# Layer 0's rows of a two-layer cross-head convolution as 128x128 products, with the crossed half of x copied within SBUF

## What was changed

In rows0 each product becomes one 128x128 matmul with 128 moving columns in place of four quadrant matmuls with 64. X and Y become one tensor XY with four regions (X: 0 and 1; Y: 2 and 3). For the moving operand the second half of each partition's columns has to stand in the other 64 partitions: two DMAs for each chunk copy it from X's region 1 into Y's second region (`CROSSED`), which is read there by the matmuls and later overwritten by the evacuation. The other steps keep their quadrants, with the regions renumbered. Loads are 4 ahead, and each is issued after the copy of an earlier chunk. The pieces of x that lie together in a partition become 2 KB where they were 4 KB, for loads and stores. The weights of rows0 are twice as wide, so a batch takes 8 masked copies for each half of the batch; orders, slots of W and the places of the spreads and makes change with it, and the warm-up matmuls go from 6 to 4.

```diff
-IN_FLIGHT = 2
+REGIONS = 2
+AHEAD = 4
-WARM_UP = 6
+WARM_UP = 4
...
-        X = sb("X", [P, PAIRS, COLS, PAIR])
-        Y = sb("Y", [P, 2, PAIRS, SIDE, PAIR])
+        XY = sb("XY", [P, 2 * REGIONS, PAIRS, SIDE, PAIR])
...
+        X = XY[:, 0:REGIONS]
+        Y = XY[:, REGIONS:]
+        CROSSED = XY[:, 2 * REGIONS - 1]
...
                 def load_x(j):
-                    if j >= IN_FLIGHT:
-                        sp.wait_ge(x_loaded[j - IN_FLIGHT], DMA)
-                    sp.dma_start(X[:, CHUNK2 * j:CHUNK2 * (j + 1)].rearrange("q a s c -> q (a s c)"), x[j]
+                    sp.dma_start(X[:, :, CHUNK2 * j:CHUNK2 * (j + 1)].rearrange("q r a s c -> q r (a s c)"), x[j]
                                  ).then_inc(x_loaded[j], DMA)
+                def cross_x(j):
+                    at = slice(CHUNK2 * j, CHUNK2 * (j + 1))
+                    sp.wait_ge(x_loaded[j], DMA)
+                    for half in range(2):
+                        here, there = slice(HALF * half, HALF * (half + 1)), slice(HALF * (1 - half), HALF * (2 - half))
+                        sp.dma_start(CROSSED[there, at].rearrange("q a s c -> q (a s c)"),
+                                     X[here, 1, at].rearrange("q a s c -> q (a s c)")).then_inc(x_crossed[j], DMA)
...
+                for j in range(2, AHEAD):
                     load_x(j)
...
+                for j in range(CHUNKS):
+                    cross_x(j)
+                    if j + AHEAD < CHUNKS:
+                        load_x(j + AHEAD)
+                    if j == 2:
+                        sp.dma_start(F[:, 1].rearrange("q f p k n -> q (f p k n)"), col_factors[1]
+                                     ).then_inc(factors_loaded[1], DMA)
+                    if j == 6:
+                        sp.dma_start(RF[:, 1], row_factors[1]).then_inc(row_factors_loaded[1], DMA)
...
                 for n in range(FILLS):
                     add("columns0", n)
-                    if n == 0:
+                    if n == 3:
                         spread_columns("columns1", 2)
-                    if n == 1:
+                    if n == 5:
                         spread_columns("columns1", 3)
...
+                def fill_rows0(n):
+
+                    if n in (0, 2):
+                        pe.wait_ge(act_spread, GROUPS_HALF * (1 + n // 2))
+                        pe.wait_ge(dve_spread, GROUPS_HALF * (1 + n // 2))
+                    weights = weights_for("rows0", n)
+                    banks = PS[:, banks_of(("rows0", n)):].rearrange("q a (r s c) -> q a r s c", r=REGIONS, c=PAIR)
                     for v in range(NEAR):
                         a, c = divmod(v, PAIR)
-                        pair = CHUNK2 * n + a
+                        last = nc.tensor.matmul(banks[:, a, :, :, c], weights[:, (NEAR * n + v) % BATCH],
+                                                XY[:, 0::2 * REGIONS - 1, CHUNK2 * n + a, :, c], start=True, stop=True)
+                    last.then_inc(full, 1)
...
                 for n in range(FILLS):
                     pe.wait_ge(x_loaded[n], DMA)
-                    if n == 2:
-                        wait_spread(pe, ("rows0", 1))
-                    fill_rows("rows0", n)
+                    pe.wait_ge(x_crossed[n], 2 * DMA)
+                    fill_rows0(n)
```

More of the change, by code:

```diff
@@ L55 @@
 DVE_FILLS = [f for f in FILL_ORDER if f[0] in ("columns0", "rows1")]
-MAKES = (("rows0", 0), ("rows0", 1), ("columns0", 0), ("rows0", 2), ("columns1", 0), ("rows0", 3), ("columns0", 1),
+MAKES = (("rows0", 0), ("rows0", 1), ("rows0", 2), ("columns0", 0), ("rows0", 3), ("columns0", 1), ("columns1", 0),
          ("columns1", 1), ("rows1", 0), ("rows1", 1), ("rows1", 2), ("rows1", 3))
[L59 to L67, removed]
+COL_MAKES = (("columns0", 0), ("columns0", 1), ("columns1", 0), ("columns1", 1))
+SLOT_OF = {"columns0": 0, "columns1": BATCHES, "rows1": 0}
+ACT_SPREADS = {("rows0", 0): 8, ("rows0", 1): 8, ("columns0", 0): 2, ("rows0", 3): 8, ("columns0", 1): 2,
+               ("columns0", 2): 2, ("columns0", 3): 2, ("columns1", 0): 2, ("columns1", 1): 2, ("columns1", 2): 2,
+               ("columns1", 3): 2, ("rows1", 0): 4, ("rows1", 1): 4, ("rows1", 2): 4, ("rows1", 3): 4}
+DVE_SPREADS = {("rows0", 0): 8, ("rows0", 1): 8, ("rows0", 2): 8, ("columns0", 0): 2, ("columns0", 1): 2,
+               ("rows0", 3): 8, ("columns0", 2): 2, ("columns0", 3): 2, ("columns1", 0): 2, ("columns1", 1): 2,
+               ("columns1", 2): 2, ("columns1", 3): 2, ("rows1", 0): 4, ("rows1", 1): 4, ("rows1", 2): 4,
+               ("rows1", 3): 4}
 def spread_by(shares, batch):
@@ L112, in cross_conv_kernel @@
         x_loaded = [sem(f"x_loaded{j}") for j in range(CHUNKS)]
+        x_crossed = [sem(f"x_crossed{j}") for j in range(CHUNKS)]
         row_factors_loaded = [sem(f"row_factors_loaded{l}") for l in range(LAYERS)]
@@ L153, in wait_slot @@
         def wait_slot(engine, batch):
[L155 to L158, removed]
+            step, nth = batch
+            if step == "columns0":
+                wait_full(engine, ("rows0", FILLS_BATCH * (nth // 2 + 1) - 1))
+            if step == "columns1":
+                wait_full(engine, ("rows0", FILLS_BATCH * (BATCHES // 2 + nth // 2 + 1) - 1))
+            if step == "rows1":
+                wait_full(engine, ("columns0", FILLS_BATCH * (nth + 1) - 1))
         def matrices(batch):
-            return W[:, WEIGHTS.index(batch) % SLOTS]
+            step, nth = batch
+            if step == "rows0":
+                return W[:, 2 * nth:2 * (nth + 1)].rearrange("q k t n -> q (k t n)").rearrange("q (t n) -> q t n", n=P)
+            return W[:, SLOT_OF[step] + nth]
         def wait_blocks(engine, batch):
@@ L170, in wait_blocks, with row_operands @@
             wait_slot(engine, batch)
-        def row_operands(batch, group, halves):
+        def row_operands(batch, group, first, halves):
             at = HALF_BATCH * halves.start
             count = HALF_BATCH * (halves.stop - halves.start)
-            first = SECOND_BANK if batch == ("rows0", 1) else MAKE_BANK
             src = PS[:, first + halves.start:first + halves.stop, 0:HALF_BATCH * CH].rearrange(
@@ L216, in _ @@
                 sp.dma_start(KD[:, :, :, :].rearrange("q l k s -> q (l k s)"), col_diag).then_inc(diag_loaded, DMA)
[L217 to L224, removed]
+                for j in range(2, AHEAD):
                     load_x(j)
                 for j in range(CHUNKS):
+                    cross_x(j)
[7 more added lines that the diff above has]
+                for j in range(CHUNKS):
                     wait_dve_done(sp, ("rows1", j))
-                    sp.dma_start(out[j], X[:, CHUNK2 * j:CHUNK2 * (j + 1)].rearrange("q a s c -> q (a s c)")
+                    sp.dma_start(out[j], X[:, :, CHUNK2 * j:CHUNK2 * (j + 1)].rearrange("q r a s c -> q r (a s c)")
                                  ).then_inc(stored, DMA)
@@ L279, in _, with copy, spread_first @@
                 nc.scalar.activation(unused[:, :], ident[:, 0:1], ACT.Copy).then_inc(table_loaded, 1)
-                def copy(dst, src, group):
-                    nc.scalar.activation(dst, src, ACT.Copy, scale=mask[:, group:group + 1]).then_inc(act_spread, 1)
+                def copy(dst, src, group, masks):
+                    nc.scalar.activation(dst, src, ACT.Copy, scale=masks[:, group:group + 1]).then_inc(act_spread, 1)
+                def spread_first(half):
+                    batch = ("rows0", 0)
+                    for group in range(GROUPS_HALF, GROUPS):
+                        dst, src = row_operands(batch, group, MAKE_BANK, slice(half, half + 1))
+                        copy(dst, src, group, mask8)
                 def spread_rows(step, nth):
@@ L287, in spread_rows @@
                     wait_blocks(act, batch)
-                    for group in range(GROUPS_HALF):
-                        dst, src = row_operands(batch, group, slice(int(batch in DVE_SPREADS), 2))
-                        copy(dst, src, group)
+                    for group in range(GROUPS if step == "rows0" else GROUPS_HALF):
+                        dst, src = row_operands(batch, group, MAKE_BANK, slice(int(batch in DVE_SPREADS), 2))
+                        copy(dst, src, group, mask8 if step == "rows0" else mask)
                 def spread_columns(step, nth):
@@ L297, in spread_columns @@
                         dst, src = column_operands(batch, group)
-                        copy(dst, src, group)
+                        copy(dst, src, group, mask)
                 def evacuate(step, n):
@@ L310, in evacuate @@
                         nc.scalar.activation(dst, columns_of(first), ACT.Copy).then_inc(act_done, 1)
                 act.wait_ge(masks_ready, 6)
-                spread_rows("rows0", 0)
-                spread_rows("rows0", 1)
+                wait_made(act, ("rows0", 0))
+                spread_first(0)
+                spread_first(1)
                 for n in range(FILLS):
```

(105 more changed lines are left out.)

49 lines of the change are left out of this document (24 added, 25 removed).

## The computation

```python
def layer(x, w, qw1, qw2, kw1, kw2, qdd, kdd):      # x: 1, 16, T, S
    x = x.reshape(b, G, M, t, s)                    # G = 1, M = 16
    ret = einsum('BGMTS,GMN->BGNTS', x, w + eye(16))
    hq = einsum('BGMTS,BTGIM->BGITS', x, qw1)       # I = 2
    ret = ret + einsum('BGITS,BTGIM->BGMTS', hq, qw2)
    hk = einsum('BGMTS,BSGIM->BGITS', x, kw1)
    ret = ret + einsum('BGITS,BSGIM->BGMTS', hk, kw2)
    ret = ret + x * qdd[.., T] + x * kdd[.., S]
    return ret

x = layer(x, L0...)
x = layer(x, L1...)
```

## The kernel as it stood

| | before |
|---|---|
| median time of 2 runs | 130.19 us (129.91 to 130.46) |
| profiled execution, its own time | 128.91 us |
| its span, slowest of 8 cores | 127.1 us (cores 125.9 to 127.1) |
| PE (TensorE matmul) busy | 107.5 us, 85% |
| PEld (TensorE weight load, overlaps PE) busy | 97.7 us, 77% |
| DVE (VectorE) busy | 73.0 us, 57% |
| ACT (ScalarE) busy | 54.6 us, 43% |
| moved by DMA | 18.45 MB, mean 145 GB/s |
| chain of waits that ended last | PE 78%, DVE 10%, issue 9% |

### Profiler output for the unedited kernel

One profiled execution on the slowest core, in us unless ns is written; L12 is line 12 of the kernel. 1 busy time (PEld: TensorE's weight loads), 2 busy tenths in 40 slices (PEclk: granted clock), 3 DMA queues, 4 the chain that ended last, 5 costly groups with the idle time before them and its releaser, 6 DMA issues.

```text
span 127.1 us, 6896 instructions; the slowest of 8 cores (125.9 to 127.1 us)
## 1 busy us (share of the span) xinstructions
PE 107.5 (85%) x3276; PEld 97.7 (77%) x3276; DVE 73.0 (57%) x100; ACT 54.6 (43%) x78; POOL 20.1 (16%) x18
## 2 busy tenths in 40 slices
PE   5995999909959679995998999999999979978940
PEld 2444988909959569994988899989999969867930
DVE  5519033703498940359669686966565637446550
ACT  3109427951687367677357686767500000000000
POOL 2019387007704910000000000000000000000000
PEclk9999999996899999999999999999999999999996
DMA  2968586986769710000000000000066765574574
GB/s 62 256 226 237 201 266 186 263 212 202 246 195 244 195 77 5 5 8 3 5 5 0 5 5 5 5 5 0 5 268 258 304 272 201 215 320 171 219 282 165
DMA packets 5371, 18.45 MB, mean 145 GB/s; under 512 B 608, under 2 KB 736, under 8 KB 5344
## 3 DMA queue, kind: packets, MB, share of 16 engines
q1 hardware_dynamic: 5120, 17.62, 41.4%
q10 hardware_dynamic: 224, 0.41, 1.3%
HBM read 9.63 MB, written 8.39 MB: 142 GB/s over the span
## 4 chain that ended last, share of the span: by engine, by line
PE 78%; DVE 10%; issue 9%; POOL 0%; POOLq 0%; DVEq 0%
PE PS L491 49%; PE PS L505 17%; PE PS L548 6%; DVE W L379 5%; DVE Y L409 4%; PE PS L540 3%; PE PS L527 3%; DVE X L409 1%; POOL ident L237 0%; POOL ident L235 0%; POOLq L237 0%; DVEq L142 0%; POOLq L597 0%
## 5 line engine op out<-in xcount | busy, mean ns | idle before, releaser
L491 PE MATMUL PS<-X,W 64*64 64x64 f32 x1024 | 33.5, 292 | 5.0 <-issue 3.5
L491 PEld LDWEIGHTS PS<-X,W 64*64 64x64 f32 x1024 | 31.3, 155 | 6.8 <-issue 6.7
L491 PE MATMUL PS<-Y,W 64*64 64x64 f32 x1024 | 31.3, 292 | 3.0 <-issue 3.0
L491 PEld LDWEIGHTS PS<-Y,W 64*64 64x64 f32 x1024 | 29.9, 150 | 4.2 <-issue 4.2
L409 DVE TENSOR_TENSOR X<-PS,X 128x1024 f32<-128x1024 f32 x16 | 19.6, 1224 | 15.0 <-PE PS L491 13.6
L409 DVE TENSOR_TENSOR Y<-PS,Y 128x1024 f32<-128x1024 f32 x16 | 19.3, 1219 | 8.9 <-PE PS L505 5.3
L307 ACT ACTIVATE Y<-PS 128x1024 f32<-128x1024 f32 x16 | 16.4, 1022 | 16.7 <-PE PS L491 16.6
L379 DVE TENSOR_SCALAR W<-PS,mask 128x256 f32<-128x256 f32 (+1 forms) x32 | 15.3, 544 | 11.1 <-PE PS L527 10.9
L310 ACT ACTIVATE X<-PS 128x1024 f32<-128x1024 f32 x16 | 16.4, 1028 | 11.3 <-PE PS L505 11.3
L505 PE MATMUL PS<-Y,W 64*64 64x128 f32 x512 | 18.3, 271 | 1.7 <-DVE Y L409 1.6
L505 PE MATMUL PS<-X,W 64*64 64x128 f32 x512 | 18.6, 271 | 0.9 <-DVE Y L409 0.7
(11 more groups left out here) (24 smaller groups left out, 25.3 us busy)
## 6 DMA issues: line engine op xcount, KB each, us to landing
X<-in_x_dram SPq DMA_DIRECT2D x16, 512.0 KB, 5.3
out_dram<-X SPq DMA_DIRECT2D x16, 512.0 KB, 3.3
RF<-in_row_factors_dram SPq DMA_DIRECT2D x1, 288.0 KB, 7.6
F<-in_col_factors_dram ACTq DMA_DIRECT2D x1, 256.0 KB, 7.5
F<-in_col_factors_dram SPq DMA_DIRECT2D x1, 256.0 KB, 6.2
RF<-in_row_factors_dram SPq DMA_DIRECT2D x1, 144.0 KB, 2.9
RF<-in_row_factors_dram ACTq DMA_DIRECT2D x1, 144.0 KB, 3.6
KD<-in_col_diag_dram SPq DMA_DIRECT2D x1, 128.0 KB, 7.8
```

What stands on the lines that cost most here:

```text
L491: last = nc.tensor.matmul(banks[HALF * j:HALF * (j + 1), i, a, :, c], weights[at, (NEAR * n + v) % BATCH], moving, start=True, stop=True)
```

## Forecast, written ahead of the run

The prediction took DMA, with the added copies, to bound rows0, ending at about 55 us. It summed 130.2 + 1 (rows0) - 1.5 (columns) + 0.5 (stores) to about 130.2 us, range 125.5 to 136 us.

## Timing with the edit

Run time went up by 21.9%.

The changed kernel takes 158.97 us (median of 11 runs, 157.03 to 160.97) against 130.19 us (median of 10 runs, 129.36 to 132.28): a ratio of 1.219 (95% interval 1.213 to 1.225), 22% slower. The prediction was 130.2 us with 125.5 to 136.

What follows compares the result with a forecast made beforehand.

Steps and rivals of the forecast that it cites:

- the price of a product: In rows0, a product of two records with 128 columns takes about 0.22 us, 1.75 us a fill against 1.94.
- The one condition it set for TensorE: In rows0, the 3 us saved over 16 fills holds only if the wider weight loads stay hidden.
- The saving expected of TensorE: In rows0, fills of 1.75 us in place of 1.94 save TensorE 3 us over 16 fills.
- The prediction's best case of 125 us: Engines stay full and pieces are free: rows0 ends at 50 us; faster by over 2% had 0.31.
- The gaps in rows0: TensorE's gaps for x, some 5 us; without any wait for x, rows0 would end near 47 us.
- the last copy: In rows0, the last copy was expected at 53 us and the end of rows0 at about 55 us.
- The price of the copies: In rows0's DMA, the copies add 4.2 MB, 10 to 14 us of all engines.
- The 2 KB pieces: In DMA, halving x's pieces to 2 KB adds a cost put at 0 to 6 us.
- The first fill: At the start of rows0, four loads ahead put the first copy behind other loads; start 1 to 2 us later.
- The columns: In the columns, gaps of 0.72 and 0.91 us follow VectorE's spreads; moving these later gains 1.5 us.
- Rows1 and the stores: At the end of the kernel, stores in 2 KB pieces may cost 0.5 us.
- its slow side: Each 2 KB piece costs nearly what a larger one did: copies end near 59 us, kernel 136 us; slower had 0.35.

## Afterwards

### Why the prediction was wrong

**The main cause: each row of rows0 now has 128 columns read one after the other, where four quadrants read 64 each at once, and each column read costs 1.79 ns.** Merging the quadrants doubles the time of a fill, and so does the step: every product reads every fourth float32 of a partition, 16 bytes apart, and a column so read takes 1.79 ns whether TensorE's granted clock is 1.2 or 2.4 GHz, against 0.91 ns for neighbouring values at 2.4 GHz (about 1.7 ns at 1.2 GHz). A 64x64 quadrant pays the same 1.79 ns (128 records in 3.94 us, four at work: 115 ns for 64 columns), but the four overlap. The full array, half of which holds the zeros between the two 64x64 blocks, takes 229 ns for each of a product's two records, so a fill of 8 products takes 3.75 us instead of 1.94 us. Over 16 fills that is 29 us: TensorE's busy time in rows0 grew from 35.9 to 65.5 us, its idle time there fell from 6.7 to 0.4 us, and rows0 took 23.4 us longer. With the reads alone made adjacent the changed kernel took 142.6 us instead of 158.97 us. With the PSUM writes made adjacent instead it stayed at 159.7 us, and with half the weight loads for the same columns at 158.6 us. The Trainium skill states in "SBUF — State Buffer", section "Specifications (TRN2)", that SBUF has lines of 16 bytes and full bandwidth needs at least two hits on a line. The runs agree: one hit a line costs 1.79 ns a column, four hits 0.91 ns. Two hits a line, or a step other than 16 bytes, were not run, so that the line and not the step as such sets the price is not shown here.

**The step of the prediction that failed is the price of a product.** It took 0.22 us a product from the warm-up matmuls. Those read the same 128 neighbouring columns four times over, so they priced the array, not this read; the products took 0.46 us. Two rows of the page before gave a sign of it: a record of 64 columns at L491 (step of four) took 292 ns on average, one of 128 columns at L505 (four neighbours at a time) only 271 ns. The prediction took the 1.94 us of a fill for the plain speed of quadrants, which a full array would match. It was their speed at double the price: with adjacent reads and writes the quadrants took 1.05 us a fill, and the full array with adjacent reads 1.92 us. The one condition it set for TensorE, that the wider weight loads stay hidden, was met: with half of them the pace stayed at 1.78 ns a column.

**The saving expected of TensorE was hardly there either.** With adjacent reads and the copies left out, two fills took 3.84 us, against 3.88 us before and 3.5 us in the prediction, and that kernel, which pays neither for the step nor for the copies, took 130.19 us beside 132.16 us for the kernel before. The prediction's best case of 125 us was not reached even so. Nor was the time of a fill what held the end of rows0 at 54 us in the kernel before, where the prediction called TensorE the limit: with adjacent reads and writes in the quadrants a fill fell from 1.94 to 1.05 us, and rows0 still ended at 55.0 us.

**The gaps in rows0 were misread.** The prediction counted a gap of 3.11 us before 28.59 us in the trace of the kernel before as a wait for x. The row after the gap is a make of matrices, half done, whose operands were ready: 19 of its 32 records had run from 24.6 us on. A load of x can't end such a gap. No gap of TensorE in that rows0 ends with a load of x. What this one goes with is the supply of instructions: a block of 16 KB landed at 27.02 us, and TensorE went on at 28.59 us. All 12 gaps of that kernel that the profile puts down to "issue" end so, 1.3 to 1.6 us after a block; that the block is their cause was not tested. In the changed kernel rows0 has a third of the records and no such gap. More loads in flight did end the loading earlier (at about 38 instead of 47 us with adjacent reads and without the copies), and rows0 still ended at 53.7 us against 53.95 us.

**DMA: the order of events right, the sizes mixed.** The prediction had the last copy land at 53 us; it landed at 54.1 us, and the engines fell idle. But the prediction took rows0 to end two microseconds after the last copy, and rows0 ran on to 81.6 us. The price of the copies, 4.2 MB, was set at 10 to 14 us of all 16 engines and was about 18 us (46.3% of 156.1 us is 72.3 us in the queue, against 54.0 us without the copies) and 22.6 us in the kernel with adjacent reads. So the time of the last copy came out near in part by luck: the copies cost more than expected, and the engines, expected to be busy nine tenths of the time, had no idle time to speak of. The 2 KB pieces, feared for up to 6 us, cost nothing clear of the spread: 54.0 us with them, and 52.6 and 56.6 us in two kernels with 4 KB pieces. The first fill was to start 1 to 2 us later and started 4.2 us later, as the first two copies, issued from 8.3 us on behind three loads, had landed only at 15.6 us. With the reads adjacent the copies are the whole loss: with them the kernel took 142.6 us, without them 130.19 us, beside 132.1 and 132.2 us for the kernel before.

**The columns and the end.** With the spreads moved away from VectorE's first adds the columns took 1.0 us less, where 1.5 us was expected. Rows1 and the stores took 2.4 us more, where 0.5 us was expected; they take 40.6 us without the copies too (38.6 us before), so the copies are not the cause. TensorE's gaps put down to "issue" grew there from 3.0 to 4.7 us; why was not tested.

The range missed by 23 us at its upper end, because its slow side held only DMA's risks and none for a product's price, which rested on a single row of another access pattern.

### What to carry to other kernels

Price a matmul from rows with the same access pattern of the moving operand: where one shape takes as long for 64 columns as another for 128, ask what the read costs before merging small tiles that run side by side into one large one. Four quadrants may be hiding a slow read that the full array will show in full. Before pricing what a stage gains from a faster product, or from earlier loads, find what ends its gaps: here a fill at half its time left the end of rows0 where it was. And a copy within SBUF takes the same 16 engines as the loads: count it at its own price and at its place in the queue, where the first one stands behind every load already issued.

### What the runs showed of the hardware

- Reading float32 with a step of 16 bytes gave 1.79 ns a column at both clock levels, on 64 and on 128 partitions, with records of 64, 128 and 256 columns. With neighbouring values it was 0.91 ns at the full granted clock and about 1.7 ns at half of it.
- Writing PSUM with the same step cost nothing that these runs can show on the full array: a fill took 2.02 us with it and without it. The Trainium skill says in "PSUM — Partial Sum Buffer", section "Specifications (TRN2)", that any non-contiguous access slows matmuls significantly; here the measurement differs, and it decides, down to 116 ns for a record of 128 columns.
- Copies of 128 KB within SBUF, in pieces of 2 KB between the two halves of the partitions, cost 4.4 to 5.4 us of the 16 engines for each MB, by the difference to the one profile without them, more than the stores to DRAM (about 2.5 us a MB in the kernel before). Such totals differ between profiles with the same transfers: 52.6 and 56.6 us in the kernel before and in it with adjacent reads and writes, 72.3 and 76.8 us in the changed kernel and in it with adjacent writes.
- In the kernel before with adjacent reads and writes, TensorE could do a pair of fills in 2.1 us, yet in rows1 the pairs began 4 to 5 us apart. Each of the gaps put down to "issue" ended 1.3 to 1.6 us after a block of 16 KB of instructions had landed, about 128 matmul records with their weight loads; packets of that queue landed 4 to 5 us apart there. TensorE's busy time fell from 107.5 to 89.8 us and the kernel gained 1.2%.
